# Routing one-hots built in PSUM, the last two states of a scan gated and projected directly, and moved conversions

### What does this kernel compute?

```python
# state-space layer: I = 256 channels, N = 16 states, T = 256 steps
conv = silu(sum(conv_w[k] * xp[:, k:k + T] for k in range(4)) + conv_b)
ts, Bm, Cm = split(conv @ xproj_w)
delta = softplus(ts @ dt_w + dt_b);  A = -exp(A_log);  gate_a = silu(gate)
def step(state, ...):
    new = exp(A * d_t) * state + d_t * B_t * h_t
    y = einsum('bin,bn->bi', new, C_t) + D * h_t
    return new, y * g_t
x = x + ssm @ out_w + out_b
# mixture of experts, used twice
top_vals, top_idx = top_k(softmax(x @ router_w), 2);  weights = top_vals / sum(top_vals)
for e in range(8):
    w_e = sum(weights * (top_idx == e))
    out += w_e * ((x @ w_up[e]) * silu(x @ w_gate[e])) @ w_down[e]
```

### What was edited?

The one-hot rows are compared in PSUM, against expert numbers that stand beside the residual's bank, by one operation over both chunks and both choices, and multiplied by the weights in one more; there were a conversion and four operations on SBUF. States 14 and 15 no longer go into the sum: GpSimd makes the products of the gate and their C rows ahead (at states 9 and 11), the states are multiplied by those, and projected straight into the output bank. Fewer warm-up products stand ahead of the first transposes. The second quarter of the gate weights is converted by GpSimd instead of ScalarE; the bias addition moves from state 9 to state 6; one more slice of up_lo goes ahead of the norm powers. The second half of the shares goes to the output bank by TensorE instead of a fold on VectorE.

```diff
-GATE_AT = (2, 4, 7)
-BIAS_AT = 9
+GATE_AT = (4, 7)
+BIAS_AT = 6
+GATED_AT = (9, 11)
-WARM = {"scan": 6, "stats": 4, "power": 7, ...}
+WARM = {"scan": 6, "stats": 2, "power": 1, ...}
@@ GpSimd
-            pool.wait_ge(s["m_dx"], 1)
+            pool.wait_ge(s["d_gate1"], 16)
+            nc.gpsimd.tensor_copy(gate_hi[:, halves(1, 4)], gate_raw[:, halves(1, 4)]).then_inc(s["w_ghp"], 1)
             gate_low(1)
             for n in range(NS - 1):
                 if n == BIAS_AT:
                     pool.wait_ge(s["d_bias"], 16)
                     nc.gpsimd.tensor_tensor(X[:], X[:], bias[:, 0:1, :].broadcast_to([P, NC, H]), ALU.add).then_inc(s["m_bs"], 1)
+                if n in GATED_AT:
+                    i = GATED_AT.index(n)
+                    late = NS - LATE + i
+                    pool.wait_ge(s[f"d_c{c_part[late]}"], 16)
+                    pool.wait_ge(s["m_g"], IT)
+                    row = c_rows[:, late:late + 1, :].broadcast_to([P, IT, T])
+                    nc.gpsimd.tensor_tensor(gated[:, i], gact[:], row, ALU.mult).then_inc(s["m_cg"], 1)
...
+                if n >= NS - LATE:
+                    pool.wait_ge(s["m_cg"], LATE)
+                    factor = gated[:, n - NS + LATE]
+                else:
+                    factor = c_rows[:, n:n + 1, :].broadcast_to([P, IT, T])
+                nc.gpsimd.tensor_tensor(st[:, n % NST], st[:, n % NST], factor, ALU.mult).then_inc(s["m_mulp"], 1)
...
             up_low(0)
+            up_low(1)
             for c in range(NC):
                 norm_pow(0, c)
-            up_low(1)
@@ VectorE, after the scans
-            for c in range(NC):
-                row = c_rows[:, NS - 1:NS, chunk(c)].broadcast_to([P, IT, P])
-                nc.vector.tensor_tensor(st[:, (NS - 1) % NST, :, chunk(c)], two(bank(LAST_STATE_BANK))[:, :, chunk(c)], row,
-                                        ALU.mult).then_inc(s["m_mulv"], 1)
+            dve.wait_ge(s["m_cg"], LATE)
             dve.wait_ge(s["m_g"], IT)
-            for c in range(NC):
-                dve.wait_ge(s["m_y"], c + 1)
+            dve.wait_ge(s["m_y"], 1)
+            for c in range(NC):
                 nc.vector.tensor_tensor(yg[:, :, chunk(c)], y_bank(c), gact[:, :, chunk(c)], ALU.mult).then_inc(s["m_yg"], 1)
+                nc.vector.tensor_tensor(st[:, (NS - 1) % NST, :, chunk(c)], two(bank(LAST_STATE_BANK))[:, :, chunk(c)],
+                                        gated[:, LATE - 1, :, chunk(c)], ALU.mult).then_inc(s["m_mulv"], 1)
@@ VectorE, routing
-                nc.vector.tensor_copy(idxf[:], idx8[:, :, 0:2]).then_inc(s["r_if"], 1)
-                dve.wait_ge(s["r_if"], q + 1)
+                expert = bank(X_BANKS[1])[:, experts_at].unsqueeze(1).unsqueeze(1).broadcast_to([P, NC, 2, NE])
+                index = idx8[:, :, 0:2].unsqueeze(3).broadcast_to([P, NC, 2, NE])
+                chosen = bank(X_BANKS[1])[:, chosen_at].rearrange("p (c k e) -> p c k e", c=NC, k=2)
+                nc.vector.tensor_tensor(chosen, expert, index, ALU.is_equal).then_inc(s["r_sp"], 1)
+                dve.wait_ge(s["r_sp"], q + 1)
                 dve.wait_ge(s["r_w2"], q + 1)
-                for c in range(NC):
-                    for k in range(2):
-                        ins = nc.vector.tensor_scalar(spread_w[:, c, k], iota8[:], idxf[:, c, k:k + 1], w2[:, c, k:k + 1],
-                                                      ALU.is_equal, ALU.mult)
-                ins.then_inc(s["r_w"], 1)
+                each = w2[:].unsqueeze(3).broadcast_to([P, NC, 2, NE])
+                nc.vector.tensor_tensor(spread_w[:], chosen, each, ALU.mult).then_inc(s["r_w"], 1)
@@ VectorE, the shares
                     weigh_shares(q, i)
-                    if i > 1:
-                        add_shares(q, i - 1)
-                add_shares(q, PAIRS - 1)
+                    if i:
+                        add_shares(q, i)
-                nc.vector.tensor_tensor(acc[:, 0], acc[:, 0], acc[:, 1], ALU.add).then_inc(s["f_fo"], 1)
@@ VectorE, before the first mixture
+            nc.vector.tensor_copy(bank(X_BANKS[1])[:, experts_at], iota8[:]).then_inc(s["w_iop"], 1)
@@ TensorE
-            pe.wait_ge(s["m_var"], 1)
+            pe.wait_ge(s["m_rstd"], 1)
             warm(5, WARM["power"])
             for c in range(NC):
                 pe.wait_ge(s["m_xm"], c + 1)
                 nc.tensor.transpose(bank(c)[:, 0:P], xn[:, c, :], ident[:]).then_inc(s["m_xt"], 1)
+            warm(5, 2)
...
-            for c in range(NC):
-                for n in range(NS - LATE, NS):
-                    ins = add_state(n, c)
-                ins.then_inc(s["m_y"], 1)
             pe.wait_ge(s["d_outw"], 16)
+            def project(c, y, stop=False):
+                for it in range(IT):
+                    ins = nc.tensor.matmul(x_bank(c), y[:, it, chunk(c)], outw[:, it, :], start=False, stop=stop and it == IT - 1)
+                return ins
+            pe.wait_ge(s["m_mulp"], NS - 1)
+            for c in range(NC):
+                project(c, st[:, (NS - 2) % NST])
             for c in range(NC):
                 pe.wait_ge(s["m_yg"], c + 1)
-                for it in range(IT):
-                    ins = nc.tensor.matmul(x_bank(c), yg[:, it, chunk(c)], outw[:, it, :], start=False, stop=it == IT - 1)
-                ins.then_inc(s["m_out"], 1)
+                project(c, yg)
+                pe.wait_ge(s["m_mulv"], c + 1)
+                project(c, st[:, (NS - 1) % NST], stop=True).then_inc(s["m_out"], 1)
...
+                pe.wait_ge(s["f_ac"], (PAIRS - 1) * (q + 1))
+                for c in range(NC):
+                    nc.tensor.matmul(x_bank(c), acc[:, 1, chunk(c)], ident[:], start=False, stop=False)
```

More of the change, by code:

```diff
@@ L65 @@
 D_BANKS = (2, 0, 1, 5, 3)
-WARM = {"scan": 6, "stats": 4, "power": 7, "norm0": 5, "norm1": 1, "norm2": 5}
+WARM = {"scan": 6, "stats": 2, "power": 1, "norm0": 5, "norm1": 1, "norm2": 5}
 V_NS, V_INB, V_CW, V_CB, V_ALOG, V_D, V_UVB, V_GAMMA, V_BETA, V_END = 0, 1, 5, 13, 15, 47, 49, 52, 54, 56
@@ L72 @@
  d_b d_c0 d_c1 d_c2 d_wd d_wr d_wb d_out
- w_zero w_ident w_iota w_io8 w_one w_edge w_row w_cum w_cbias w_A w_gh w_gl w_uh w_ul w_rh w_rl w_vh w_vl w_dh w_dl w_q
+ w_zero w_ident w_iota w_io8 w_iop w_one w_edge w_row w_cum w_cbias w_A w_gh w_ghp w_gl w_uh w_ul w_rh w_rl w_vh w_vl w_dh w_dl w_q
  m_st m_ag m_var m_rstd m_xm m_xt m_xc m_ph m_tap m_tapa m_tapp m_h m_pg m_g m_xp m_xe m_dt m_abs m_e m_neg m_na m_v m_p m_ln m_delta
[L75 to L78, removed]
+ m_dx m_dxp m_t m_brow m_brow2 m_xet m_btok m_dxt m_dxT m_diag m_dbxd m_dh m_dA m_dbx m_scan m_cg m_mulp m_mulv m_sum m_y m_yg m_out m_bs
+ n_xc n_rx n_st n_ag n_var n_rstd n_xm n_xt n_hi n_lo
+ r_lg r_sum r_top r_ix r_sp r_half r_th r_w2 r_w
+ f_G f_U f_sg f_in f_ih f_il f_wT f_wt f_rw f_dn f_tm f_ac f_to f_y
  a_xt a_pb a_b a_q a_k a_pu a_u a_pv a_v a_sc a_rl a_sq a_av a_ua a_wo a_bs
@@ L153, in build @@
         w2 = sb("w2", [P, NC, 2])
-        idxf = sb("idxf", [P, NC, 2])
         spread_w = sb("spread_w", [P, NC, 2, NE])
@@ L180, in build @@
             c_rows = sb1("c_rows", [P, NS, T])
+            gated = sb1("gated", [P, LATE, IT, T])
             dA_space = sb1("dA_space", [P, NDA * IT * T])
@@ L221, in turned @@
             return bank((5, 1)[c] if l == 1 else 4 + c)[:, 0:P]
+        experts_at = slice(256, 256 + NE)
+        chosen_at = slice(288, 288 + NC * 2 * NE)
         def shares_bank():
@@ L305, in gate_low @@
             def gate_low(k):
-                pool.wait_ge(s["w_gh"], k + 1)
+                pool.wait_ge(s["w_ghp"], 1) if k == 1 else pool.wait_ge(s["w_gh"], max(k, 1))
                 cols = halves(k, 4)
@@ L342, in _ @@
                     nc.gpsimd.tensor_tensor(X[:], X[:], bias[:, 0:1, :].broadcast_to([P, NC, H]), ALU.add).then_inc(s["m_bs"], 1)
+                if n in GATED_AT:
[5 more added lines that the diff above has]
+                    nc.gpsimd.tensor_tensor(gated[:, i], gact[:], row, ALU.mult).then_inc(s["m_cg"], 1)
                 pool.wait_ge(s["m_scan"], n + 1)
                 pool.wait_ge(s[f"d_c{c_part[n]}"], 16)
-                row = c_rows[:, n:n + 1, :].broadcast_to([P, IT, T])
-                nc.gpsimd.tensor_tensor(st[:, n % NST], st[:, n % NST], row, ALU.mult).then_inc(s["m_mulp"], 1)
+                if n >= NS - LATE:
[4 more added lines that the diff above has]
+                nc.gpsimd.tensor_tensor(st[:, n % NST], st[:, n % NST], factor, ALU.mult).then_inc(s["m_mulp"], 1)
             def up_low(k):
@@ L477, in _ @@
                 if n in GATE_AT:
-                    gate_high(1 + GATE_AT.index(n))
+                    gate_high(2 + GATE_AT.index(n))
                 if n == 0:
@@ L718, in _ @@
             dve.wait_ge(s["m_scan"], NS)
+            dve.wait_ge(s["m_cg"], LATE)
+            dve.wait_ge(s["m_g"], IT)
+            dve.wait_ge(s["m_y"], 1)
             for c in range(NC):
-                row = c_rows[:, NS - 1:NS, chunk(c)].broadcast_to([P, IT, P])
```

(52 more changed lines are left out.)

### What did one profiled run look like?

The page is one execution under the profiler, slowest core; times in us unless marked ns, Lnnn a source line. Parts: engine busy times, 40 slices in busy tenths (PEclk is TensorE's granted clock), DMA queues, the critical chain, the costliest instruction groups (busy, mean ns, idle before and its releaser), DMA issues.

```text
span 132.1 us, 2155 instructions; the slowest of 8 cores (130.7 to 132.2 us)
## 1 busy us (share of the span) xinstructions
PE 111.4 (84%) x756; PEld 100.6 (76%) x756; DVE 96.5 (73%) x198; ACT 69.2 (52%) x153; POOL 56.3 (43%) x59
## 2 busy tenths in 40 slices
PE   4986987399999999910999999967999899988962
PEld 4975875289999887900799999955897799988961
DVE  2646499996899728699169999886565639969791
ACT  3039789999999541520257672004703666774000
POOL 6205200899969936999000299803111000074000
PEclk9999999855999999995599999999999999999998
DMA  3893077999797000000039900000000018950001
GB/s 82 152 243 148 10 156 268 243 283 290 119 216 309 20 0 0 0 0 0 2 126 173 234 27 0 5 2 0 0 0 0 0 24 206 169 164 0 5 0 40
DMA packets 4490, 12.28 MB, mean 93 GB/s; under 512 B 782, under 2 KB 2304, under 8 KB 3968
## 3 DMA queue, kind: packets, MB, share of 16 engines
q1 hardware_dynamic: 4336, 12.12, 36.3%
q10 hardware_dynamic: 144, 0.03, 0.2%
HBM read 11.96 MB, written 0.18 MB: 92 GB/s over the span
## 4 chain that ended last, share of the span: by engine, by line
PE 55%; DVE 17%; ACT 7%; DMA 7%; issue 6%; POOL 5%; SPq 1%; DVEq 0%; POOLq 0%; ACTq 0%
PE ps L963 12%; DMA wt_rem<-wt 6%; PE ps L1004 5%; PE ps L882 5%; PE ps L949 5%; PE ps L1005 4%; PE ps L1009 4%; DVE spread_w L770 4%; PE ps L877 2%; PE ps L876 2%; PE ps L875 2%; PE ps L1051 2%; DVE ps L806 2%; ACT dA_space L454 2%; PE ps L1131 2%
## 5 line engine op out<-in xcount | busy, mean ns | idle before, releaser
L780 DVE TENSOR_TENSOR ps<-sg,ps 128x512 f32<-128x512 f32 x22 | 15.3, 694 | 8.6 <-PE ps L1009 6.8
L368 POOL TENSOR_TENSOR sg<-sg,wt_rem 128x512 f32<-128x512 f32 x6 | 7.7, 1291 | 30.0 <-DMA wt_rem<-wt 16.9
L708 DVE TENSOR_TENSOR_SCAN st<-dA_space,ps 128x512 f32<-128x512 f32 x15 | 17.6, 1207 | 1.9 <-PE ps L949 1.0
L346 POOL TENSOR_TENSOR st<-st,c_rows 128x512 f32<-128x512 f32 x15 | 18.5, 1284 | 0.0
L963 PE MATMUL ps<-st,ident 128*128 128x256 f32 x64 | 17.4, 420 | 1.3 <-POOL st L346 1.3
L507 ACT ACTIVATE sg<-ps 128x512 f32<-128x512 f32 x22 | 12.9, 596 | 7.3 <-PE ps L1009 7.2
L524 ACT CAST inner_parts<-ps 128x512 fp32r<-128x512 f32 x22 | 12.8, 583 | 5.4 <-DVE ps L780 5.4
L963 PEld LDWEIGHTS ps<-st,ident 128*128 128x128 f32 x64 | 13.0, 214 | 3.2 <-POOL st L346 1.5
L784 DVE TENSOR_TENSOR inner_parts<-ps,inner_parts 128x512 fp32r<-128x512 f32 x22 | 15.1, 684 | 0.1
L454 ACT ACTIVATE dA_space<-delta,A 128x255 f32<-128x255 f32 x32 | 14.2, 502 | 0.6 <-DVE delta L660 0.6
L882 PE MATMUL ps<-ident 128*128 128x128 f32 x82 | 12.0, 302 | 2.5 <-POOL ident L317 2.0
(11 more groups left out here) (184 smaller groups left out, 258.4 us busy)
## 6 DMA issues: line engine op xcount, KB each, us to landing
wt_all<-wt SPq DMA_DIRECT2D x2, 1024.0 KB, 9.7
up_raw<-up_w SPq DMA_DIRECT2D x2, 704.0 KB, 14.8
down<-down_w SPq DMA_DIRECT2D x1, 1408.0 KB, 22.2
wt_rem<-wt SPq DMA_DIRECT2D x4, 288.0 KB, 4.1
c_rows<-bc SPq DMA_DIRECT2D x2, 512.0 KB, 7.7
c_rows<-bc SPq DMA_DIRECT2D x1, 1024.0 KB, 12.7
gate_raw<-gate_w SPq DMA_DIRECT2D x2, 352.0 KB, 6.9
gate_raw<-gate_w SPq DMA_DIRECT2D x1, 704.0 KB, 8.3
```

What stands on the lines that cost most here:

```text
L346: nc.gpsimd.tensor_tensor(st[:, n % NST], st[:, n % NST], row, ALU.mult).then_inc(s["m_mulp"], 1)
L708: nc.vector.tensor_tensor_scan(out=out, data0=dA[:, n % NDA].rearrange(flat), data1=bank(2 + n % 4), initial=0.0, op0=ALU.mult, op1=ALU.ad ...
L780: nc.vector.tensor_tensor(two(u_bank(j)), sg[:, j], two(u_bank(j)), ALU.mult).then_inc(s["f_in"], 1)
```

### How fast was the old version?

| What | Before |
|---|---|
| median of 3 runs | 133.96 us |
| the profiled execution's own time | 133.99 us |
| its span, slowest core (core 5) | 132.2 us |
| cores, shortest and longest span | 130.7, 132.2 us |
| mean granted clock of the cores | 0.945 to 0.974 |
| TensorE busy | 111.4 us (84%) |
| VectorE, ScalarE, GpSimd busy | 96.5, 69.2, 56.3 us |
| granted clock from 26 to 29, 29 to 31 us | 0.76, 0.51 |
| granted clock from 54.0 to 62.3, 62.3 to 69.0 us | 0.76, 0.54 |
| TensorE busy from 54.0 to 62.3 us | 2.32 of 8.30 us |
| TensorE busy from 69 to 85 us | 15.78 of 16.00 us |
| bias, from its issue at 20.26 to landing | 17.5 us |
| GpSimd, first norm power of the mixture starts | 50.28 us |

### What happened to the run time?

Change in run time: -4.4%.

| What | Before | After |
|---|---|---|
| median | 133.94 us (4 runs, 133.47 to 134.17) | 129.02 us (4 runs, 127.24 to 130.25) |
| ratio (see below) | 1 | 0.9562, 95% interval 0.9454 to 0.967 |
| the profiled execution's own time | 133.99 us | 130.25 us |
| its span, slowest core | 132.2 us | 128.4 us |
| cores, shortest and longest span | 130.7, 132.2 us | 122.1, 128.4 us |

The kernel is faster. Its four times (127.24, 128.79, 129.26 and 130.25 us) spread over 3 us where they spread over 0.7 before, and so do its cores. In some executions the cores of a die are granted a lower clock whatever the kernel, and ratios are taken without executions set apart for that or lying over 1.5% above the fastest, which leaves 127.24 and 128.79 for the kernel after.

The account below looks back on a forecast made before the run. Four places on the path that sets the end, with GpSimd setting the scan stage's tail: 133.96 - 1.9 (weight products earlier) - 3.0 (clock) - 1.2 (folds) - 0.4 (second routing) = 127.4 us, range 124.0 to 130.2.

Parts of the forecast that it names:

- The start: Before the scans: ten warm-up products ahead of the transposes instead of 18, first projection near 8.0, 1.3 us off.
- GpSimd sets the tail of the scan stage: Scan stage: GpSimd, not another engine, decides the end; its last state leaves at 51.2 against 45.95 us.
- The bias addition: Scan stage, tenth state to seventh: GpSimd reaches it near 30, stands about 6 us until the bias lands at 36.5.
- The first norm power at 54.6: After the scan stage: two slices of up_lo (3.4) stand ahead of it; starts at 54.6 against 50.28 us.
- The routing: First mixture: VectorE operations no longer held beside GpSimd; TensorE starts weight products at 60.4 instead of 62.30 us.
- 4.1 us of lateness: Ahead of the first routing: the state of the hidden rows comes some 4.1 us late.
- the forecast's own two marks: First mixture: norm power at 54.6 against 50.28, weight products at 60.4 against 62.30 us.
- The clock: Behind the first weight products: TensorE no longer idles first, so the 0.54 clock until 69.0 goes, 3.0 us.
- The fold: Both layers: the fold of the shares (0.43, with its wait) leaves, about 0.6 us each.
- The second routing: Second layer's routing, with GpSimd idle: gives 0.4 us.

### Why the prediction came out right, and where its terms were off

The time moved as forecast and lies in the range (127.4 us, range 124.0 to 130.2, measured 129.02), though the slowest of the four executions, 130.25 us, does not. The time fell by 4.9 us, and that has two main causes of opposite sign. The small VectorE operations of the routing no longer wait for GpSimd, which in the kernel before held TensorE still for 5.98 us and was followed by a granted clock of 0.54, close to the lower of its two levels (1.2 of 2.4 GHz): that part alone, put into the kernel before, took it from 134.1 to 125.69 us. Against it, the addition of the bias was moved to a place where its data has not landed: with the transfer alone issued earlier the changed kernel takes 122.20 instead of 129.02 us. The other parts (the start, the moved gate conversion and the fold of the shares) were not run alone; their sizes below are read from the traces.

- **The start, forecast 1.3 us earlier with the first projection near 8.0.** It began at 8.07 us instead of 9.43, and the projections take the same time as before (1.10 and 1.03 us). What the forecast did not have is that GpSimd gets its first state 2.7 us earlier (23.34 against 26.05 us), and that the granted clock of 0.76 and 0.51 between 26 and 31 us is gone (1.00 in both stretches). That gain is lost again in the wait for the bias.
- **GpSimd sets the tail of the scan stage.** That is so in the changed kernel, where the chain of waits of core 5 runs through GpSimd from 38.10 to 51.10 us. In the kernel before it runs through TensorE from 27.37 to 50.1. The forecast's times are not touched by this, as it counted the norm power from GpSimd's own products, but it is why the kernel before gains nothing from an early bias (on another chip, over the cores with a mean granted clock of 0.94 or more, spans of 131.8 us on average with the bias early and 131.5 without).
- **The bias addition: GpSimd stands for about 6 us, until 36.5.** The mechanism was right and the size was off. I took the landing of one core and shifted it by the gain at the start. On that core it landed at 38.10, not earlier than before (37.88) and 19.3 us after its issue where it had been 17.5, with a wait of 7.84 us; over the cores it landed between 31.9 and 38.1, 14.0 to 19.3 us after its issue. This is the mis-sized term: the slowest core sets the time, and there the landing is 1.6 us late. The products behind it took 14.2 us instead of 14.7, so the last state left GpSimd at 52.3 us instead of the forecast 51.2. Why the landing differs so much from core to core no run shows.
- **The first norm power at 54.6, behind two slices of up_lo.** It started at 56.32: 1.1 us from the line above and 0.6 more from a step that the forecast did not have. The subtraction of the router weights on VectorE, both inputs in SBUF, took 1.86 us instead of 0.16 while the slices ran, and the statistics stand behind it. With the bias issued early and the second slice put back behind the norm powers, it took 0.24 us, and the way from the bias addition to the end was 0.7 us shorter on each core than with the bias issued early alone.
- **The routing: weight products at 60.4, 4.1 us of lateness made good and 1.9 gained.** They started at 62.49 against 62.30 before. The norm power was 6.0 us late, and the routing made 5.85 of that good; by the forecast's own two marks it was to be 6.2. It is the same on every core: 12.0 us from the norm power to the weight products before, 6.2 after. The reason held too. Operations with one input in PSUM took 0.20 and 0.19 us with GpSimd at work; the same two with all inputs in SBUF took 1.38 and 1.59 and cost 1.7 us on each core. The forecast counted the held operations as two, by their two lines; they are five, a conversion (1.61 us, and 0.17 in the second mixture) and four that compare and weigh (5.65 and 0.87), which changes nothing in the sum.
- **The clock: 3.0 us.** The clock of 0.54 is gone, the stretch behind the weight products had 1.00. From the weight products to the first total the kernel is 3.13 us shorter, 0.61 of it by the fold, so about 2.5 for the clock: 0.5 too much in the forecast. Core 5 has the most of it. From the weight products to the end of the span the eight cores need 68.9 to 69.9 us before and 66.9 to 67.1 with the routing changed alone, and 0.4 of that difference is the second routing.
- **The fold, 0.6 in each mixture.** From the start of the last down product to the first total it is 0.74 and 0.73 us instead of 1.35 and 1.38: 0.61 and 0.65 gained, as forecast.
- **The second routing, 0.4.** From the logits to the weight products it is 2.20 us instead of 2.58, as forecast.

The traces are of one execution, which took 130.25 us, so its account is 1.2 us longer than the median's. It gained 3.7 us (133.99 to 130.25) where 6.5 were forecast. The missing 2.8 are 2.1 at the weight products of the first mixture (62.49 against 60.4: 1.1 by the landing, 0.6 by the held subtraction, 0.4 by the routing), 0.5 by the clock and 0.2 in the rest. In the other three executions the time was 1.0 to 3.0 us shorter; that the bias landed earlier on their slowest cores would do it, but they have no trace.

The late states (gate times C row made ahead, both projected directly) are no gain alone: with only them changed the kernel took 135.98 us against 134.1. Its slowest core was the one whose bias came latest. On a core where it came in time the norm power started where it had before.

The Trainium skill, "SBUF — State Buffer", section "SBUF: two separate sides", says that VectorE and GpSimd share one pair of SBUF ports under an exclusive lock, which also a VectorE operation with two SBUF inputs needs when GpSimd reads SBUF. The traces agree: 0.16 us alone and 1.86 us beside GpSimd for the subtraction of two SBUF tensors, 0.19 and 1.38 us for the comparison in SBUF, 0.20 us for the one with an input in PSUM.

### What carries over to other kernels?

Before an operation is moved ahead on an in-order engine, look up when its last input lands, on every core and not on one: the idle time in front of it at its old place (here 0.7 to 2.9 us on three cores, nothing on the other five) says that it stood just at the edge. A small transfer (here 128 KB behind 3.9 MB) that is wanted early belongs ahead of the large ones in the queue; it pays only where something waits for it, as the same edit gained nothing in the kernel before. And where a tiny VectorE operation takes as long as a large GpSimd one beside it, put one of its inputs into PSUM before anything else is tuned. If it stands ahead of TensorE, the gain is the wait and the low clock behind it. When cores wait for transfers of varying length, compare kernels by the distance from that wait to the end of each core: it resolved 0.7 and 1.7 us here, where the medians of whole executions did not.

### What did the runs show of the hardware?

- **A hold costs more than its own time.** In the kernel before, five tiny operations took 7.2 us beside GpSimd, and 1.0 us with GpSimd idle. TensorE idled 5.98 us for them and then had a granted clock of 0.54 for 6.7 us; a wait of 1.68 us at the same place left the clock at 1.00. In the changed kernel the idle of 7.3 us behind the missing bias was followed by a clock of 0.51 from 38 to 44 us, there without a price, as the chain of waits runs through GpSimd until 51.10 us.
- **The landing of a small transfer behind large ones varies by core.** The bias landed between 31.9 and 38.1 us over the eight cores of one execution; issued ahead of the rows it landed 7.3 us after its issue on the slowest core, no core waited, and the times of the kernel spread over 0.15 us instead of 3.0.
- **Operations with two SBUF tensors as inputs are held as well, and not every operation on SBUF alone is.** The held ones of the kernel before had one tensor as input, and I had not looked for others. The subtraction of the router weights (0.16 us alone, 1.86 beside GpSimd) and the comparison in SBUF (0.19 and 1.38) show it for two. The searches for the top values (MAX8, 0.24 us for two) and for their places (0.16 us each), with GpSimd at work and with GpSimd idle, were not held.
